# Local attention with 64x64 score tiles, a bias in the exponential, and neighbour values moved by DMA

**Profiler page.** One profiled execution on the slowest core, in us unless ns is written; L12 is line 12 of the kernel. 1 busy time (PEld: TensorE's weight loads), 2 busy tenths in 40 slices (PEclk: granted clock), 3 DMA queues, 4 the chain that ended last, 5 costly groups with the idle time before them and its releaser, 6 DMA issues.

```text
span 791.8 us, 12632 instructions
## 1 busy us (share of the span) xinstructions
PE 658.4 (83%) x4825; PEld 414.7 (52%) x4825; DVE 562.2 (71%) x984; ACT 444.3 (56%) x717; POOL 283.3 (36%) x161
## 2 busy tenths in 40 slices
PE   3559999997888689999988897677845798989896
PEld 2136767675444356766765454344633555546443
DVE  6898999994265579999972478949984575667201
ACT  4839989994212379999972144331211565556664
POOL 4445766660030556666731444314542000000000
PEclk9869999999899899999999899779986999999899
DMA  6400000000000000000000001635551000000000
GB/s 206 109 1 1 1 1 2 1 2 1 1 0 0 1 1 1 1 2 1 1 2 2 0 1 40 139 81 67 66 68 22 2 1 4 1 5 1 30 15 14
DMA packets 16871, 17.71 MB, mean 22 GB/s; under 512 B 5762, under 2 KB 13356, under 8 KB 16812
## 3 DMA queue, kind: packets, MB, share of 16 engines
q1 hardware_dynamic: 16812, 16.91, 10.1%
HBM read 12.51 MB, written 4.19 MB: 21 GB/s over the span
## 4 chain that ended last, share of the span: by engine, by line
PE 36%; DMA 6%; SPq 6%; DVE 6%; issue 5%; ACT 3%; POOL 1%; DVEq 0%; POOLq 0%
DMA arena<-parts_dram 5%; PE pE L1470 5%; SPq L310 4%; PE pA L1354 3%; PE pC L1263 3%; PE pB L1361 3%; DVE nm L976 2%; SPq L327 2%; PE pB L1219 2%; PE pE L1302 2%; PE pC L1184 1%; PE pA L1195 1%; PE pE L1188 1%; PE pB L1273 1%; PE pA L1287 1%
## 5 line engine op out<-in xcount | busy, mean ns | idle before, releaser
L976 DVE TENSOR_REDUCE nm<-pA 128x1 f32<-128x512 f32 (+3 forms) x224 | 109.9, 531 | 53.8 <-PE pA L1356 53.3
L376 POOL TENSOR_TENSOR arena<-arena 128x512 f32<-128x512 f32 x64 | 85.3, 1354 | 116.9 <-DVE arena L879 63.0
L385 POOL TENSOR_TENSOR rn<-ss,mhalf 128x16 f32<-128x16 f32 x32 | 104.8, 3274 | 14.5 <-DVE ss L843 11.5
L644 ACT ACTIVATE arena<-pB 128x512 f32<-128x512 f32 x136 | 78.5, 603 | 47.1 <-PE pB L1363 44.2
L1354 PE MATMUL pA<-arena 128*128 128x512 bf16 (+3 forms) x256 | 69.6, 315 | 32.7 <-DMA arena<-parts_dram 16.8
L1263 PEld LDWEIGHTS pC<-arena 128*128 128x128 f32 x512 | 61.1, 194 | 17.3 <-ACT arena L523 17.0
L1263 PE MATMUL pC<-arena 128*128 128x128 f32 x512 | 66.2, 283 | 2.7 <-ACT arena L523 2.6
L1361 PE MATMUL pB<-arena 128*128 128x512 bf16 (+3 forms) x217 | 57.1, 308 | 2.9 <-ACT arena L644 2.9
L1219 PE MATMUL pB<-identf,arena 128*128 128x128 f32 x256 | 37.6, 293 | 23.4 <-DVE arena L879 22.6
L1354 PEld LDWEIGHTS pA<-arena 128*128 128x128 bf16 x256 | 25.7, 101 | 57.5 <-DVE nm L976 19.4
L519 ACT ACTIVATE arena<-pB 64x512 f32<-64x512 f32 x64 | 37.9, 592 | 31.2 <-PE pB L1219 30.5
(11 more groups left out here) (225 smaller groups left out, 1533.9 us busy)
## 6 DMA issues: line engine op xcount, KB each, us to landing
arena<-parts_dram SPq DMA_DIRECT2D x24, 192.0 KB
parts_dram<-arena SPq DMA_DIRECT2D x4, 768.0 KB, 4.1
arena<-wqkv SPq DMA_DIRECT2D x2, 768.0 KB, 5.0
arena<-parts_dram SPq DMA_DIRECT2D x24, 64.0 KB
x_tok<-x SPq DMA_DIRECT2D x4, 256.0 KB, 3.7
out<-lru_out SPq DMA_DIRECT2D x4, 256.0 KB, 2.3
arena<-w SPq DMA_DIRECT2D x2, 341.0 KB
rope_sb<-rope SPq DMA_DIRECT2D x1, 512.0 KB, 3.8
```

Source lines behind the costliest of these rows:

```text
L376: pool.tensor_tensor(ropeA[:, v].rearrange("p (h d) -> p h d", h=HEADS), raw[:, g % 2, v].rearrange("p (h d) -> p h d", h=HEADS), table[:, ...
L385: pool.tensor_tensor(rn[:, g % 2, :], ss[:, g % 2, :], mhalf[:, :], ALU.pow).then_inc(s("rn_done"), 1)
L644: act.activation(dst, src, ACT.Exp).then_inc(s("e_done"), 1)
L976: dve.tensor_reduce(nm[:, b % 2, qt, 2 * r + heads.start:2 * r + heads.stop], src, AX.X, ALU.max, negate=True).then_inc(s("m_done"), 1)
```

**Timings so far.**

| | before |
|---|---|
| time, median of 2 runs | 794.52 us (790.5 to 798.54) |
| the profiled execution | 793.82 us, span 791.8 us |
| mean granted TensorE clock | 0.937 of full speed |
| one stage in the middle of layer 2, from 347.15 to 355.90 us | 8.75 us, granted clock 1.00 |
| busy in it: TensorE, VectorE, ScalarE, GpSimd | 8.72, 8.48, 8.00, 5.78 us |

**Computes.**

```python
def local_attention(q, k, v):            # 8 heads, 64 channels, WINDOW = 64
    bq = q.reshape(b, h, w, WINDOW, d) * QK_SCALE
    bk, bv = look_around(bk), look_around(bv)   # the window before, and the own one: 128 keys
    sim = jnp.einsum('bhwid,bhwjd->bhwij', bq, bk)
    mask = (i < j) | (i > j + WINDOW) | (j == -1)
    sim = jnp.where(mask, -jnp.finfo(sim.dtype).max, sim)
    attn = jax.nn.softmax(sim, axis=-1)
    out = jnp.einsum('bhwij,bhwjd->bhwid', attn, bv)

def _layer(x, ...):
    q, k, v = jnp.split(shift_token(x) @ wqkv, 3, axis=-1)
    q, k = l2norm(q) * qs, l2norm(k) * ksc
    q, k = rotary_xpos(q, k)
    x = x + local_attention(q, k, v) @ wo
    ...                                   # layernorm, gated feed-forward
```

**Modification.** Queries and keys go, by one ScalarE copy, into a ring `qkT` that keeps the keys of the tile before. The scores are 16 products of 64x64 array tiles (head `a` by window `w`), so the rows of `pC` are the queries of both windows and its columns are heads. The maximum is taken negated and serves as the bias of eight exponentials, which read `pC`. VectorE copies the values once, and two DMAs move the halves that the other window needs. GpSimd does the clamp of the sums of squares. The weight `wo` is laid out anew on the host for the order of the heads.

```diff
+RING = WIN + SEQ
+TILES_AT = ((0, 0), (1, 1), (0, 1), (1, 0))
...
-        q_diag = take(2 * 1024).rearrange("p (s v r a q) -> p s v r a q", s=2, v=WINS, r=PAIRS, a=2)
-        kT = take(2 * 1024).rearrange("p (s r a k) -> p s r a k", s=2, r=PAIRS, a=2)
+        qkT = take(2 * PAIRS * RING).rearrange("p (n r t) -> p n r t", n=2, r=PAIRS)
...
+            for g in range(LAYERS * TILES):
+                sp.wait_ge(s("zeroed"), 4)
+                sp.wait_ge(s("v_copied"), g + 1)
+                if g >= 3:
+                    sp.wait_ge(s("o_ps"), g - 2)
+                if g >= 2:
+                    sp.wait_ge(s(f"v_moved{g % 2}"), 32 * (g // 2))
+                sp.dma_start(vw0[0:WIN, g % 4, :, :], vw1[0:WIN, g % 4, :, :]).then_inc(s(f"v_moved{g % 2}"), 16)
+                sp.dma_start(vw0[WIN:P, (g + 1) % 4, :, :], vw1[WIN:P, g % 4, :, :]).then_inc(s(f"v_moved{g % 2}"), 16)
...
 # GpSimd
-            pool.memset(q_diag, 0.0).then_inc(s("zeroed"), 1)
-            pool.memset(kT, 0.0).then_inc(s("zeroed"), 1)
-            pool.memset(vw0, 0.0).then_inc(s("zeroed"), 1)
+            pool.memset(qkT[:, :, :, 0:WIN], 0.0).then_inc(s("zeroed"), 1)
+            pool.memset(vw0[WIN:P, 0, :, :], 0.0).then_inc(s("zeroed"), 1)
...
-                    pool.wait_ge(s("ss_clamped"), g + 1)
+                    pool.wait_ge(s("ss_done"), g + 1)
+                    pool.tensor_scalar(ss[:, g % 2, :], ss[:, g % 2, :], 1e-24, None, ALU.max).then_inc(s("ss_clamped"), 1)
...
 # ScalarE
+                        at = WIN + (c % TPB) * P
-                        for a in range(2):
-                            h = slice(64 * a, 64 * a + 64)
-                            act.activation(
-                                q_diag[h, c % 2, :, :, a, :].rearrange("p v r q -> p r v q"),
-                                pB[h, 0, :].rearrange("p (r v q) -> p r v q", r=PAIRS, v=WINS), ACT.Copy)
-                        k_ps = pB[:, 1, :].rearrange("p (r k) -> p r k", r=PAIRS)
-                        act.activation(kT[:, c % 2, :, 0, :], k_ps, ACT.Copy).then_inc(s("qkT_copied"), 1)
-                        act.activation(kT[:, (c + 1) % 2, :, 1, 0:WIN], k_ps[:, :, WIN:P], ACT.Copy).then_inc(s("k_kept"), 1)
+                        act.activation(qkT[:, :, :, at:at + P], pB[:, :, :].rearrange("p n (r k) -> p n r k", r=PAIRS),
+                                       ACT.Copy).then_inc(s("qkT_copied"), 1)
...
-                        act.wait_ge(s("subbed"), e + 1)
-                        act.activation(prob[:, e % 2, :], prob[:, e % 2, :], ACT.Exp).then_inc(s("exped"), 1)
+                        act.wait_ge(s("max_done"), e + 1)
+                        if e >= 2:
+                            act.wait_ge(s("pT_ps"), e - 1)
+                        for u in range(HEADS):
+                            act.activation(prob[:, e % 2, u * P:(u + 1) * P], pC[:, u // PAIRS, (u % PAIRS) * P:(u % PAIRS + 1) * P],
+                                           ACT.Exp, bias=mx[:, e % 2, u:u + 1]).then_inc(s("exped"), 1)
...
-                        act.activation(vw1[:, g % 4, :, 0:DH], v_ps, ACT.Copy)
-                        act.activation(vw0[0:WIN, g % 4, :, 0:DH], v_ps[0:WIN], ACT.Copy)
-                        act.activation(vw0[WIN:P, (g + 1) % 4, :, 0:DH], v_ps[WIN:P], ACT.Copy).then_inc(s("v_copied"), 1)
...
 # VectorE
-                        dve.tensor_scalar(ss[:, g % 2, :], ss[:, g % 2, :], 1e-24, None, ALU.max).then_inc(s("ss_clamped"), 1)
+                        dve.wait_ge(s("v_ps"), g + 1)
+                        if g >= 4:
+                            dve.wait_ge(s("o_ps"), g - 3)
+                            dve.wait_ge(s(f"v_moved{g % 2}"), 32 * (g // 2 - 1))
+                        dve.tensor_copy(vw1[:, g % 4, :, 0:DH], pE[:, 0, :].rearrange("p (h d) -> p h d", h=HEADS)).then_inc(s("v_copied"), 1)
...
-                        dve.tensor_reduce(mx[:, c % 2, :], pC[:, :, :].rearrange("p v (r k) -> p (v r) k", r=PAIRS),
-                                          AX.X, ALU.max).then_inc(s("max_done"), 1)
-                        dve.tensor_tensor(prob[:, c % 2, :].rearrange("p (u k) -> p u k", k=P),
-                                          pC[:, :, :].rearrange("p v (r k) -> p (v r) k", r=PAIRS),
-                                          mx[:, c % 2, :].unsqueeze(2).broadcast_to([P, 8, P]),
-                                          ALU.subtract).then_inc(s("subbed"), 1)
+                            dve.wait_ge(s("exped"), HEADS * (c - 1))
+                        dve.tensor_reduce(mx[:, c % 2, :], pC[:, :, :].rearrange("p a (r k) -> p (a r) k", r=PAIRS),
+                                          AX.X, ALU.max, negate=True).then_inc(s("max_done"), 1)
...
 # TensorE
-                            pe.wait_ge(s("subbed"), c)
+                            pe.wait_ge(s("exped"), HEADS * c)
-                        for w in range(WINS):
+                        own = WIN + (c % TPB) * P
+                        for a, w in TILES_AT:
                             m = 1 if w else (2 if first else 0)
-                            pe.matmul(pC[:, w, :].rearrange("p (r k) -> p r k", r=PAIRS), identb[:, :],
-                                      mask0_sb[:, m, :].unsqueeze(1).broadcast_to([P, PAIRS, P]), start=True, stop=False)
+                            h = slice(64 * a, 64 * a + 64)
+                            pe.matmul(pC[64 * w:64 * w + 64, a, :].rearrange("p (r k) -> p r k", r=PAIRS), identb[h, h],
+                                      mask0_sb[h, m, :].unsqueeze(1).broadcast_to([64, PAIRS, P]), start=True, stop=False)
                         pe.wait_ge(s("qkT_copied"), c + 1)
-                        for w in range(WINS):
-                            for r in range(PAIRS):
-                                keys = kT[:, c % 2, r, 0, :] if w else kT[:, c % 2, r, :, 0:WIN]
-                                dst = pC[:, w, r * P:(r + 1) * P]
+                        for r in range(PAIRS):
+                            for a, w in TILES_AT:
+                                h = slice(64 * a, 64 * a + 64)
+                                dst = pC[64 * w:64 * w + 64, a, r * P:(r + 1) * P]
+                                keys = qkT[h, 1, r, own:own + P]
                                 if not w:
-                                    dst = dst.rearrange("p (a k) -> p a k", a=2)
-                                mm = pe.matmul(dst, q_diag[:, c % 2, w, r, :, :].rearrange("p a q -> p (a q)"),
-                                               keys, start=False, stop=(r == PAIRS - 1))
+                                    dst = dst.rearrange("p (x k) -> p x k", x=2)
+                                    keys = qkT[h, 1, r, own - WIN:own + WIN].rearrange("p (x k) -> p x k", x=2)[:, ::-1, :]
+                                mm = pe.matmul(dst, qkT[h, 0, r, own + w * WIN:own + (w + 1) * WIN], keys,
+                                               start=False, stop=(r == PAIRS - 1))
                         mm.then_inc(s("scored"), 1)
...
-                        for w in range(WINS):
-                            vals = vw1 if w else vw0
-                            for r in range(PAIRS):
-                                for a in range(2):
-                                    u = w * PAIRS + r
-                                    mm = pe.matmul(pE[64 * a:64 * a + 64, w, r * (DH + 1):(r + 1) * (DH + 1)],
-                                                   pT[:, u * P + 64 * a:u * P + 64 * a + 64],
-                                                   vals[:, e % 4, 2 * r + a, :], start=True, stop=True)
+                        for q in range(max(e - 1, 0), e + 1):
+                            pe.wait_ge(s(f"v_moved{q % 2}"), 32 * (q // 2 + 1))
+                        for u in range(HEADS):
+                            a, r = divmod(u, PAIRS)
+                            for w in range(WINS):
+                                vals = vw1 if w else vw0
+                                mm = pe.matmul(pE[64 * w:64 * w + 64, a, r * (DH + 1):(r + 1) * (DH + 1)],
+                                               pT[:, u * P + 64 * w:u * P + 64 * w + 64],
+                                               vals[:, e % 4, 2 * r + a, :], start=True, stop=True)
```

More of the change, by code:

```diff
@@ L143, in network @@
         pT = take(1024)
-        o_tok = take(2 * 512).rearrange("p (s v r d) -> p s v r d", s=2, v=WINS, r=PAIRS)
+        o_tok = take(2 * 512).rearrange("p (s r a d) -> p s r a d", s=2, r=PAIRS, a=2)
         nmT_bank = pE[0:3 * H1, 1, 0:SEQ // 2].bitcast(bf16)
@@ L243, in network @@
         b1_ps b1_done
-        qk_ps squared ss_done rn_done ss_clamped raw_done ropeA_done ropeB_done rope_added roped qkT_ps qkT_copied k_kept v_ps v_copied
-        scored max_done subbed exped pT_ps pT_copied o_ps rsum_done normed oT_ps oT_copied
+        qk_ps squared ss_done rn_done ss_clamped raw_done ropeA_done ropeB_done rope_added roped qkT_ps qkT_copied v_ps v_copied v_moved0 v_moved1
```

(65 more changed lines are left out.)

2 lines of the change are left out of this document (removed).

**Predicted.** TensorE's order was taken to bound the stage: masks start at 4.3 us, scores end at 5.9, 3.7 us remain, making 9.6 instead of 8.75. Over some 28 stages 24 us more, less perhaps 2, gave 815 us, between 793 and 835.

**After the run.** The kernel now needs 2.3% more time.

The changed kernel took 811.81 us (median of 11 runs, 800.03 to 818.59) against 792.32 us of the kernel before (10 runs, 784.22 to 801.6): a ratio of 1.0233, 95% interval 1.0165 to 1.0301. It is slower; whether by more than 2% the interval leaves open.

A forecast was written before the change was run, and what follows sets the result against it.

The forecast's parts named there:

- the savings of VectorE and ScalarE would not count: Full stages: VectorE losing subtraction and clamp, ScalarE losing four copies, would not shorten TensorE's own order.
- The premise, that TensorE sets the stage of the kernel before: Stage before, 8.75 us: TensorE busy nearly throughout, other engines' savings counting only as far as its order can use them.
- The count of ScalarE's copies: ScalarE in each stage: the change was said to take away four of its copies.
- the masks would wait for the exponentials and start at 4.3 us of the stage: Score bank: next tile's masks wait for eight exponentials behind the merged transpose copy, starting at 4.3 us.
- an exponential of 128 columns with a bias would cost 0.2 to 0.27 us, 2.1 for eight: ScalarE: sized from 0.58 us steps of 512 columns with a bias, less 384 columns at the long copy's rate.
- masks and scores on four tiles would take 1.6 us together: TensorE in each stage: masks and scores at 1.6 us instead of 2.6, the sixteen score products near 1.15 us.
- The 2.6 us set against it: TensorE in the kernel before: the forecast's length for masks and scores together.
- the first stages would give back about 2 us: First stages, taken as bound by VectorE: they give back perhaps 2 us.
- the value moves would not be met: Value moves by DMA: they have a stage or more of time and should delay nothing.
- The forecast's 24 us less 2: Whole kernel: 24 us more over some 28 full stages of 9.6 us, less perhaps 2 from the first stages.

**Why the prediction was right.**

The main cause of the slower kernel is the new hold on the score bank. The bank has one buffer. Before, VectorE's subtraction freed it in the stage before; now the masks and scores of the next tile (the masks are products that write the mask into the bank ahead of the scores) wait until the last of eight exponentials with a bias has read it, and these run on ScalarE behind the copy of the new transposes. TensorE waits 1.58 us for that in each stage; the masks start 1.83 us later in the stage, the tiled masks and scores give back only 1.23, and with 0.05 us less in the rest the stage goes from 8.75 to 9.31 us. Two edits of the changed kernel show it. With the exponentials moved ahead of the copy and no work changed, the stage fell to 8.85 us and the kernel to 787.64 us, a ratio of 0.9914 to the kernel before (0.9849 to 0.9979), where the change as made has 1.0233. With one exponential without a bias, the stage fell to 8.21 us and the kernel to 772.56 us.

Point by point:

- **That the savings of VectorE and ScalarE would not count, as they don't shorten TensorE's order.** Held for the change as made: VectorE's work in a stage fell from 8.48 to 7.47 us, and it idled 1.22 us for TensorE. The premise, that TensorE sets the stage of the kernel before, was half of the truth: with the tiled scores alone TensorE had 1.26 us less to do and the stage fell by 0.29, since VectorE's order was nearly as long. The count of ScalarE's copies was off too: it loses six of seven, not four.
- **That the masks would wait for the exponentials and start at 4.3 us of the stage.** Measured: 4.26 us (345.00 to 349.26). This was the step that decided the sign.
- **That an exponential of 128 columns with a bias would cost 0.2 to 0.27 us, 2.1 for eight.** The 2.1 us are near eight times the upper end. Measured: 2.17 us for eight, of which the last is 0.39 long, so the steps are (2.17 - 0.39) / 7 = 0.254 us. It was read from two sigmoids with a bias, 0.58 us apart. The bias matters: without it, eight exponentials took 1.46 us, steps of (1.46 - 0.315) / 7 = 0.164 us, and the stage fell by the same 0.71 us. The Trainium skill, "ScalarE: Activation LUTs", What ACT_TABLE_LOAD costs, puts each per-partition pointer operand at about 93 ns of an instruction's length. Here the lengths differ by 0.075 us (0.390 against 0.315) and the steps by 0.090, so the trace agrees nearly. It also has back-to-back instructions overlap by about 93 ns; here an exponential of 0.390 us was followed after 0.254, an overlap of 0.136 us, and the measurement decides.
- **That masks and scores on four tiles would take 1.6 us together.** This term was too large: they took 1.22 us, 0.24 from masks to scores and 0.98 for the scores. The scores were sized from the sixteen value products on two tiles (1.15 us), and no row stood behind the 0.45 us left for the masks. The 2.6 us set against it add two lengths that overlap; from the masks to the next instruction it was 2.45. So a stage became 9.31 us and not 9.6, and 26 stages cost 13.1 us more, where the forecast had 24 us for 28.
- **That the first stages would give back about 2 us.** The second stages did (1.8 us), but this step missed the third stage of each layer, the first with exponentials. There the load of the exponential's table, 1.28 us, comes between the copy and the exponentials, TensorE waits 3.09 us, and then works at half its clock for some instructions: 13.22 and 13.20 us where 10.41 and 9.45 stood, 6.6 us more for both. In layer 2 some 0.8 us of that came before the load, as TensorE began the stage at half its clock; in the kernel without the value moves it did not, and the stage took 12.41 us.
- **That the value moves would not be met.** Held: without the moves the stage stayed at 9.31 us and the kernel took 812.83 us.

So that the total of 811.81 us lies so close to the 815 us forecast is partly luck. The forecast's 24 us less 2 stand against 21.2 us between the two profiled spans, but these are 13.1 in the full stages, 6.6 in the third stages and 3.3 outside the stages, less 1.8: the oversized scores, over 28 stages where 26 count, made 11 us too much, and the overlooked third stages and the rest 10 too little.

Was the change wrong to take the subtraction off VectorE? With the subtraction put back and the rest of the change kept, the kernel took 823.37 us (ratio 1.0406): VectorE, with the value copy and the subtraction both, was the limit at 9.92 us per stage, 0.66 of it a multiplication slowed beside GpSimd's work. So with the value copy on VectorE the subtraction has no room there. But the tiled scores as the only part of the change, with the subtraction on VectorE and the value copies on ScalarE as before, gave a stage of 8.46 us and a kernel of 780.46 us (ratio 0.9888), although TensorE had only 7.46 us of work in it. VectorE is the limit there, and relieving it would be the next step; of the kernels that did and kept the maximum in the exponential, the best stage was 8.85 us. The price lay in who holds the score bank, and for how long.

**What to carry to other kernels.**

Before an engine is relieved, ask which single-buffered tile its instruction freed, and when the one that takes its place frees it: here every engine had less to do and the stage grew by 0.56 us. If the new holder doesn't need the work ahead of it in its engine's order, put it first; that exchange alone took the kernel from a ratio of 1.0233 to 0.9914. Count short instructions by the steps between them, with a bias separately (0.254 against 0.164 us at 128 columns), and look at the first stage with a new function by itself, where a table load falls on a path that it used to run beside.

**What the runs showed of the hardware.**

Sixteen 64x64 products of 128 columns, placed on four array tiles in turn, took 0.98 us at full clock, where eight 128x128 products of 128 columns took 1.89 (from their start to that of the next instruction). No cost of going from one tiling to another was seen: with the tiled scores alone TensorE's work in a stage fell by 1.26 us, from 8.72 to 7.46, and masks and scores by themselves by 1.23.

A VectorE multiplication with both inputs in SBUF took 1.88 us instead of 1.22 while GpSimd was multiplying SBUF tensors, and GpSimd's pair 3.48 us instead of 2.51. The Trainium skill, "SBUF — State Buffer", Who interferes with whom, says that a VectorE tensor_tensor with both inputs in SBUF contends with GpSimd's reads; this trace agrees, with 0.66 us lost by VectorE in each stage. In the changed kernel the same multiplication took 2.31 us in the second stage of layer 2, where it met the same pair of GpSimd (3.48 us), and 1.22 where it did not.

The load of the exponential's table took 1.28 us, and the exponentials behind it started 1.30 us after it did (297.61 and 298.91 us), so the change of table cost no more than the load.

TensorE's granted clock was 0.50 of full speed (1.2 GHz) from 301.13 to 303.40 us, after a wait of 3.09 us, and 0.58 from 296.30 to 298.00, in the work behind a wait of 3.54 us. After 2.94 us, in layer 1, it was 0.57 over the next 2.10 us. In the kernel with the subtraction put back it was 0.50 in some stages and 1.00 in others, after the same wait of 2.46 us. With the exponentials ahead of the copy the third stage of layer 2 has a wait of 2.15 us, and the clock stayed at 1.00.
